# Key operand of the scores by strided transfers into a cleared buffer, further waits for the experts, and a new step sequence

## Chip, cores and metric

One core of one Trainium2 chip. The metric is the device time of a run in microseconds (us); the median of several runs is given.

## The reference

A block of a gated cross-attention transformer over 8 batches of 256 positions with 128 features, in fp32. Cut to what matters:

```python
# attention: 16 heads of 8 features
q = layernorm(x) @ Wq.T + bq;  k = ctx @ Wk.T + bk;  v = ctx @ Wv.T + bv
scores = (q @ k.T + skew(q @ Er.T)) / sqrt(8)        # causal
x = x + tanh(g_xattn) * (softmax(scores) @ v)
# mixture: 15 experts, top 3 by softmax(gate), and one shared expert of twice the width
t = layernorm(x)
a = gelu(t @ W1g.T + b1g) * (t @ W1x.T + b1x) * mult  # for each expert
x = x + tanh(g_ffn) * (sum_e comb[e] * (a_e @ W2_e.T + b2_e) + shared(t))
```

The kernel computes every expert for every token and weights with `comb`, which is zero outside the top 3. The shared expert is two further ones, so 17 in all.

## The kernel before

Everything is written out by hand for the five engines, each with its own instruction stream, and semaphores between them. One table of words, `ORDER`, lists steps as `name:batch` or `name:batch:piece` (`gate`, `up`, `down` and their kin count pairs of batches). `STEPS` is this table, and each engine walks through it and issues its own part of each step. So the place of a word decides where a step stands in the stream of each engine that has a part in it, and nothing about what it waits for. The sync engine (SP) walks through the same table and issues nearly all DMAs. Its queue serves in order: a DMA whose semaphore isn't there holds all behind it.

Attention of a batch b goes like this. `tr1`, `q`, `k`, `v` transpose and project (TensorE); `qh`/`ql` and `kh`/`kl` split q and k into a high and a low fp16 part (ScalarE and VectorE). `qstore` and `kstore` write them to `q_dram` and `k_dram`. `rep` loads q back four times over as `q_rep` (96 rows: three parts of 32). `mask` (GpSimd, eight pieces, L453) and `relm` (VectorE, two pieces, L660, into `q_rel8`) multiply `q_rep` with one-hot masks for the relative position term, and `rowm` (VectorE, two pieces, L649) builds `q_row` for the row maxima. `M` has sixteen pieces: four matmuls each (L799, L800) and a row maximum on VectorE (L696). While the experts haven't begun, the pieces use two banks in turn. `mtr`, `mT`, `mstore`, `mload` turn the maxima round through DRAM into row 96 of `q_key`. `T` has twelve score tiles: eight matmuls with the position term (L818), four with the key term (L827, 97 rows of `q_key` against `k_key`), an exponential on ScalarE (L523). `PV`, `evac`, `otr`, `norm` finish the batch.

The key operand `q_key` is what the change is about. A row of its first 96 rows holds the queries of one head in its own quarter of the columns, and zeros in the other three quarters. Before, `keys` (`load_keys`, L344 and L348) loads `q_kb`, 96 rows of 1024 fp16, 192 KB, and then `k_key`. `qkey` (VectorE, L668) makes four multiplications of `q_kb` with a 0/1 column of the selection mask `jm_s`, one for each quarter of `q_key`. The first tile of a batch waits for `key_ready`, `kkey_loaded` and `max_loaded`.

Experts work on pairs of batches: `gate` and `up` (three matmuls each, L771 to L773), `gelu` (ScalarE, L560), `mul` (VectorE: product L751 and weight L758), `hi` (ScalarE, L568), `lo` (GpSimd, L468), `down` (three matmuls). `route`, `comb`, `combT`, `wstore` and `wload` make the combination weights, store them to DRAM and load each as a broadcast `w_s`. `w1prep` and `w2prep` split the weights into two fp16 parts. `x2h` and `x2l` split the tokens.

Small banks are shared: `bank_of` says whether a transposition or projection uses the bank "front" (`acc`, before the experts begin) or "misc". Constants worked out from the table say where the experts change banks (`DRAIN_FROM`, 43) and up to which row piece two banks are used (`DUAL_ROWS`, 59).

## Time and profile before

| | us |
|---|---|
| median of 3 runs | 374.63 |
| lowest and highest | 373.06, 377.35 |
| the profiled execution | 376.45 |
| its span, first to last instruction | 374.7 |
| mean granted TensorE clock of the span | 0.974 |

The profile has 8736 instructions. Busy times of engines overlap. Waits are inferred from semaphores: an idle time is put down to the event that came last before the instruction. The granted clock is a share of TensorE's 2.4 GHz.

### The profile page before, as it was taken

The numbers are of one execution on the slowest core, as the hardware profiler recorded it, in microseconds if no ns is written. First come the engines' busy times: TensorE is split into PE (matmuls) and PEld (weight loads), VectorE is DVE, ScalarE is ACT, GpSimd is POOL, SyncE is SP. The second block draws the span as 40 slices with busy tenths as digits, with TensorE's granted clock in tenths as the row PEclk, the third lists the DMA queues.
The fourth block names the chain that finished last, engine by engine and source line by source line (L and its number), as shares of the span: only waits on it lengthen the run. The fifth ranks groups of instructions, "written<-read, shape, count | busy, mean of one in ns | idle before, by whom it ended". The sixth has DMA issues, their size and how long they took to land.

```text
span 374.7 us, 8736 instructions
## 1 busy us (share of the span) xinstructions
PE 302.0 (81%) x3300; PEld 191.2 (51%) x3300; DVE 286.2 (76%) x617; ACT 219.0 (58%) x371; POOL 195.8 (52%) x185
## 2 busy tenths in 40 slices
PE   1316579696698688998899799999998999889793
PEld 0114368575586254654565466645664654334341
DVE  3658978968798779898988787888778467776751
ACT  1200047464367268846696399768875896655551
POOL 2249940257503576769345665385347427456462
PEclk9999999999669899999999999999999999999998
DMA  4399035152244127613425066320033232054410
GB/s 98 95 242 311 3 94 125 47 173 56 60 128 127 55 53 187 160 30 45 125 59 165 11 191 149 100 59 1 23 125 96 78 80 62 17 168 102 146 24 29
DMA packets 30730, 36.51 MB, mean 97 GB/s; under 512 B 8152, under 2 KB 20356, under 8 KB 29632
## 3 DMA queue, kind: packets, MB, share of 16 engines
q1 hardware_dynamic: 29264, 35.36, 35.0%
q10 hardware_dynamic: 1424, 0.59, 0.6%
q8 instruction: 26, 0.43, 0.5%
q14 instruction: 16, 0.13, 0.1%
HBM read 31.56 MB, written 4.38 MB: 96 GB/s over the span
## 4 chain that ended last, share of the span: by engine, by line
PE 35%; DVE 27%; DMA 9%; ACT 9%; issue 8%; DVEq 6%; POOL 5%; POOLq 0%; ACTq 0%; SPq 0%
DVE work L758 5%; DVE negmax L696 5%; PE st L818 4%; PE st L827 4%; POOL work L468 3%; PE ot L842 3%; DVE work L751 3%; DVE q_rel L660 3%; DVEq L756 2%; PE rows L799 2%; DMA q_rep<-q_dram 2%; DMA w_s<-comb_dram 2%; DVE q_key L668 2%; DVE x_s L711 2%; PE up_bank L771 2%
## 5 line engine op out<-in xcount | busy, mean ns | idle before, releaser
L468 POOL TENSOR_TENSOR work<-work 128x512 f16<-128x512 f32 x68 | 85.0, 1255 | 102.8 <-ACT work L568 102.7
L453 POOL TENSOR_TENSOR q_rel<-q_rep,qm_s 96x512 f16<-96x512 f16 x64 | 78.8, 1251 | 23.9 <-PE st L827 15.8
L523 ACT ACTIVATE p_s<-st 128x512 f32<-128x512 f32 x96 | 54.4, 597 | 17.0 <-PE st L827 16.0
L758 DVE TENSOR_TENSOR work<-work,w_s 128x512 f32<-128x512 f32 x60 | 56.4, 940 | 7.6 <-DMA w_s<-comb_dram 1.9
L799 PE MATMUL rows<-er_s,q_rel 72*128 72x192 f16 (+11 forms) x198 | 37.4, 236 | 24.6 <-DVE negmax L696 16.8
L696 DVE TENSOR_REDUCE negmax<-rows 128x2 f32<-128x384 f32 (+11 forms) x99 | 43.0, 434 | 15.9 <-PE rows L800 14.6
L568 ACT CAST work<-work 128x512 f16<-128x512 f32 x68 | 41.8, 616 | 22.7 <-DVE work L758 16.3
L751 DVE SCALAR_TENSOR_TENSOR work<-up_bank,b1x_s,work 128x512 f32<-128x512 f32 x55 | 40.9, 744 | 15.6 <-ACT work L560 6.1
L560 ACT ACTIVATE work<-gate_bank,b1g_s 128x512 f32<-128x512 f32 x55 | 37.8, 687 | 21.3 <-PE gate_bank L773 18.4
L818 PE MATMUL st<-q_rel,er_s 100*128 100x64 f16 x768 | 41.5, 199 | 1.2 <-ACT p_s L523 0.9
L827 PE MATMUL st<-q_key,k_key 97*128 97x128 f16 x384 | 40.5, 230 | 1.6 <-DMA q_key<-max_dram 1.5
L799 PEld LDWEIGHTS rows<-er_s,q_rel 72*128 72x128 f16 x198 | 19.5, 103 | 42.0 <-DVE negmax L696 21.9
L818 PEld LDWEIGHTS st<-q_rel,er_s 100*128 100x128 f16 x768 | 34.8, 102 | 9.7 <-ACT p_s L523 4.4
L800 PE MATMUL rows<-k_h,q_row 128*128 128x192 f16 (+11 forms) x198 | 37.2, 235 | 0.0
L424 POOL TENSOR_TENSOR rstd<-var,half_s 128x2 f32<-128x2 f32 x16 | 12.0, 749 | 43.4 <-DVE var L587 43.4
L771 PE MATMUL acc<-work,w_h 128*128 128x512 f16 x68 | 25.8, 380 | 3.1 <-POOL work L468 1.5
L827 PEld LDWEIGHTS st<-q_key,k_key 97*128 97x128 f16 x384 | 25.3, 102 | 2.0 <-issue 1.9
L773 PE MATMUL acc<-work,w_l 128*128 128x512 f16 x68 | 25.8, 379 | 0.0
L772 PE MATMUL acc<-work,w_h 128*128 128x512 f16 x68 | 25.8, 379 | 0.0
L842 PE MATMUL ot<-p_s,v_s 128*32 128x128 f32 x768 | 24.7, 275 | 0.9 <-ACT p_s L523 0.7
L660 DVE TENSOR_TENSOR q_rel<-q_rep,rm_s 64x2048 f16<-64x2048 f16 x16 | 21.3, 1334 | 3.7 <-DMA q_rep<-q_dram 3.3
L771 PE MATMUL up_bank<-x_h,w_h 128*128 128x512 f16 x55 | 21.1, 385 | 2.4 <-DVE work L751 2.3
(133 smaller groups left out, 622.5 us busy)
## 6 DMA issues: line engine op xcount, KB each, us to landing
w_s<-comb_dram SPq DMA_DIRECT2D x60, 256.0 KB, 3.7
q_rep<-q_dram SPq DMA_DIRECT2D x8, 768.0 KB
work<-in_w1T SPq DMA_DIRECT2D x1, 2176.0 KB, 9.5
q_kb<-q_dram SPq DMA_DIRECT2D x8, 192.0 KB, 3.4
k_key<-k_dram SPq DMA_DIRECT2D x8, 192.0 KB, 3.7
work<-in_w2T SPq DMA_DIRECT2D x1, 1088.0 KB, 5.5
q_dram<-q_h SPq DMA_DIRECT2D x8, 128.0 KB, 1.9
k_dram<-k_h SPq DMA_DIRECT2D x8, 128.0 KB, 2.0
```

The lines of the kernel that those rows point to most:

```text
L453: nc.gpsimd.tensor_tensor(q_rel[0:96, b % 2, 2 * n:2 * n + 2, :].rearrange("p h (n i) -> p h n i", i=QI), q_rep[:, b % 2, 2 * n * S:(2 * n ...
L468: nc.gpsimd.tensor_tensor(act_parts[:, m % LAG, 1, :], act2[:, m % 2, :], act_parts[:, m % LAG, 0, :], ALU.subtract).then_inc(act_split, 1)
L523: nc.scalar.activation(p_s[:, half + kt, m, :], st[n % 2][:, :], ACT.Exp).then_inc(exp_ready, 1)
L560: nc.scalar.activation(gelu_s[:, m % 2, :], expert_banks(m)[0][:, :], ACT.Gelu, bias=b1g_s[:, e:e + 1]).then_inc(gelu_ready, 1)
L568: nc.scalar.copy(act_parts[:, m % LAG, 0, :], act2[:, m % 2, :]).then_inc(act_high, 1)
L696: nc.vector.tensor_reduce(negmax[:, b % 2, 2 * j:2 * j + 2], rows_bank(n)[:, :].rearrange("p (c t) -> p c t", c=2)[:, :, 0:L], AX.X, ALU.m ...
L751: nc.vector.scalar_tensor_tensor(out=act2[:, m % 2, :], in0=expert_banks(m)[1][:, :], scalar=b1x_s[:, e:e + 1], in1=gelu_s[:, m % 2, :], o ...
L758: nc.vector.tensor_tensor(act2[:, m % 2, :], act2[:, m % 2, :], w_s[:, n % WR, :], ALU.mult)\
L771: mm(out_, stat_h, mov_h, start=start, stop=False)
L799: mm(o, q_rel8[:, p, 128 * blk:128 * blk + 128], er8_s[:, u:u + L], start=(c == 0), stop=False)
L818: mm(to[:, 64 * c:64 * c + 64], er_s[0:100, u:u + 128], q_rel[:, b % 2, :, QI * blk:QI * blk + QI], start=(c == 0), stop=False)
L827: ins = mm(to[:, :].rearrange("t (n j g i) -> t n g j i", n=8, j=HG, g=G)[:, :, g], k_key[0:97, p, g, 128 * kt:128 * kt + 128], q.rearrang ...
```

## The change

- `qkey`, `q_kb`, `jm_s` and its input `key_mask` are gone. `q_key`'s 96 rows are cleared once, as 4096 fp32 per row for both buffers, by a memset on GpSimd (step `kclear`). Then for each batch `keyq` loads four times 24 rows of 1024 fp16, 48 KB, straight from `q_dram` into the quarter where they belong (every fourth row, one quarter of the columns); the zeros are never overwritten. The semaphore is `key_loaded`, 64 for four transfers.
- `keys` is split into `keyq` (the four loads) and `keyk` (`k_key`), with places of their own in the table. Each waits, from batch 2 on, until the tiles of two batches before are done.
- The q store waits for `key_loaded` and `rep_loaded` of two batches before, in place of `kb_loaded`; the context load waits also for `k_done`.
- Both halves of the first expert of a pair wait for the tokens (before only the gate half), and for the very first one both wait for the weights and maxima. The first `down` waits for the reads of the fifth q, fifth k and third v, in place of the last reader of the bank.
- `ORDER` is a new sequence of 1218 words (before 1217), and the constants are now written as numbers: `DRAIN_FROM` 43, `DUAL_ROWS` 59, `FRONT_USES`.

```diff
-stats1:0 xnT:0 ql:0 ln1:0 tr1:0 q:0 qh:0 k:0 stats1:1 kl:0 rowm:0:0 ln1:1 ql:1 mask:0:0 kh:0 tr1:1 q:1 mask:0:1
...
+tr1:0 stats1:0 q:0 ql:0 stats1:1 kl:0 xnT:0 k:0 v:0 vs:0 qstore:0 tr1:1 kstore:0 rowm:0:0 ql:1 ctx:0 q:1 relm:0:0
...
 STEPS = schedule()
-DRAIN = max(n for n, step in enumerate(STEPS) if step[0] == "T")
-DRAIN_FROM = min(EX * step[1] + step[2] for n, step in enumerate(STEPS) if step[0] == "gate" and n > DRAIN)
-FIRST_GATE = min(n for n, step in enumerate(STEPS) if step[0] == "gate")
-DUAL_ROWS = 1 + max(NMAX * step[1] + step[2] for n, step in enumerate(STEPS[:FIRST_GATE]) if step[0] == "M")
+DRAIN_FROM = 43
+DUAL_ROWS = 59
+FRONT_USES = {"tr1": 5, "q": 5, "k": 5, "v": 3}
 
 
 def shared_bank_uses():
     bank_of, before, last = {}, {}, {"front": None, "misc": None}
-    for n, step in enumerate(STEPS):
+    for step in STEPS:
         if step[0] in ("tr1", "q", "k", "v", "tr2", "lg", "comb", "mtr", "yback"):
-            name = "front" if step[0] in ("tr1", "q", "k", "v") and n < FIRST_GATE else "misc"
+            name = "front" if step[1] < FRONT_USES.get(step[0], 0) else "misc"
             bank_of[step], before[step] = name, last[name]
             last[name] = step
-    return bank_of, before, last["front"]
-
-
-BANK_OF, BEFORE, LAST_FRONT = shared_bank_uses()
+    return bank_of, before
+
+
+BANK_OF, BEFORE = shared_bank_uses()
 
 
 def flamingo_block(nc, x, ctxT, g_xattn, g_ffn, wqT, bq, wkT, bk, wvT, bv, erw, er_mask, q_onehot, q_mask,
-                   er8, er8_mask, q_onehot8, q_mask8, head_mask, key_mask, gateT,
+                   er8, er8_mask, q_onehot8, q_mask8, head_mask, gateT,
                    w1T, b1x, b1g, mult, w2T, b2, identity, out):
     with ExitStack() as ctx:
         def sb(name, shape, dt=F32):
...
         v_s = sb("v_s", [128, 2, NT, H, 32])
 
         q_rep = sb("q_rep", [96, 2, H * S], F16)
-        q_kb, jm_s = sb("q_kb", [96, G * S], F16), sb("jm_s", [96, HG])
         q_rel = sb("q_rel", [100, 2, H, S], F16)
         q_rel8 = sb("q_rel8", [72, 2, H * S], F16)
         q_key = sb("q_key", [128, 2, H * S], F16)
...
         q_stored, k_stored = [sem(f"q_stored{p}") for p in range(2)], [sem(f"k_stored{p}") for p in range(2)]
         rep_loaded, kkey_loaded, max_loaded = ([sem(f"{name}{p}") for p in range(2)]
                                                for name in ("rep_loaded", "kkey_loaded", "max_loaded"))
-        kb_loaded = sem("kb_loaded")
+        keys_cleared, key_loaded = sem("keys_cleared"), [sem(f"key_loaded{p}") for p in range(2)]
         out_stored = sem("out_stored")
 
         half_ready, gains_loaded, gains_ready, wq_scaled = (
...
         q_done, q_high, q_ready, k_done, k_high, k_ready, v_done, v_ready = (
             sem("q_done"), sem("q_high"), sem("q_ready"), sem("k_done"), sem("k_high"), sem("k_ready"),
             sem("v_done"), sem("v_ready"))
-        rel_ready, row_ready, rel8_ready, key_ready = (sem("rel_ready"), sem("row_ready"), sem("rel8_ready"),
-                                                     sem("key_ready"))
+        rel_ready, row_ready, rel8_ready = sem("rel_ready"), sem("row_ready"), sem("rel8_ready")
         rows_done, max_ready, mtr_done, mT_ready = sem("rows_done"), sem("max_ready"), sem("mtr_done"), sem("mT_ready")
         st_done, exp_ready = sem("st_done"), sem("exp_ready")
         pv_done, o_ready, otr_done, norm_ready = sem("pv_done"), sem("o_ready"), sem("otr_done"), sem("norm_ready")
...
 
         x_view = x.rearrange("b (t p) d -> p b t d", p=128)
         out_view = out.rearrange("b (t p) d -> p b t d", p=128)
-        N_SP, N_ATTN, N_MOE = 6, 4, 6
+        N_SP, N_ATTN, N_MOE = 5, 4, 6
 
         def bank_read(use):
             kind, n = use
...
                 p = b % 2
                 sp.wait_ge(q_ready, b + 1)
                 if b >= 2:
-                    sp.wait_ge(kb_loaded, 16 * (b - 1))
+                    sp.wait_ge(key_loaded[p], 64 * (b // 2))
+                    sp.wait_ge(rep_loaded[p], 16 * (b // 2))
                 sp.dma_start(q_dram[p, 0:2].transpose([1, 0, 2]),
                              q_h[:, p, :].unsqueeze(1).broadcast_to((128, 2, S))).then_inc(q_stored[p], 16)
                 sp.dma_start(q_dram[p, 2], q_l[:, p, :]).then_inc(q_stored[p], 16)
...
                              k_h[:, p, :].unsqueeze(1).broadcast_to((128, 2, S))).then_inc(k_stored[p], 16)
                 sp.dma_start(k_dram[p, 1], k_l[:, p, :]).then_inc(k_stored[p], 16)
 
+            def load_key_queries(b):
+                p = b % 2
+                sp.wait_ge(q_stored[p], 32 * (b // 2 + 1))
+                if b == 0:
+                    sp.wait_ge(keys_cleared, 1)
+                if b >= 2:
+                    sp.wait_ge(st_done, NTILE * (b - 1))
+                image = q_dram[p].rearrange("c (r g) s -> (c r) (g s)", g=G)
+                for j in range(HG):
+                    sp.dma_start(q_key[j:96:HG, p, j * G * S:(j + 1) * G * S], image[j::HG]).then_inc(key_loaded[p], 16)
+
             def load_keys(b):
                 p = b % 2
-                if b:
-                    sp.wait_ge(key_ready, b)
-                sp.dma_start(q_kb[:, :], q_dram[p].rearrange("c (r g) s -> (c r) (g s)", g=G)).then_inc(kb_loaded, 16)
                 sp.wait_ge(k_stored[p], 32 * (b // 2 + 1))
                 if b >= 2:
                     sp.wait_ge(st_done, NTILE * (b - 1))
...
             sp.dma_start(bq_s[:, :], bq).then_inc(wq_loaded, 16)
             sp.dma_start(hm_s[:, :], head_mask).then_inc(attn_loaded, 16)
             sp.dma_start(rm_s[:, :], q_mask8).then_inc(attn_loaded, 16)
-            sp.dma_start(jm_s[:, :], key_mask).then_inc(attn_loaded, 16)
             sp.dma_start(qm_s[:, :], q_mask).then_inc(attn_loaded, 16)
             sp.dma_start(er_f[:, :], erw).then_inc(attn_loaded, 16)
             sp.dma_start(er8_f[:, :], er8).then_inc(attn_loaded, 16)
...
                     store_k(b)
                 if name == "rep":
                     load_rep(b)
-                if name == "keys":
+                if name == "keyq":
+                    load_key_queries(b)
+                if name == "keyk":
                     load_keys(b)
                 if name == "xrest":
                     load_x(2, B, x_loaded)
                 if name == "ctx" and b + 2 < B:
+                    sp.wait_ge(k_done, b + 1)
                     sp.wait_ge(v_ready, b + 1)
                     load_ctx(b + 2)
                 if name == "wconst":
...
                     if b:
                         pool.wait_ge(tr1_done, b)
                     normalise(b, xn, mv, rstd, rstd1_ready, centred1, xn1_ready)
+                if name == "kclear":
+                    nc.gpsimd.memset(q_key[0:96, :, :].rearrange("p r c -> p (r c)").bitcast(F32), 0.0)\
+                        .then_inc(keys_cleared, 1)
                 if name == "mask":
                     n = step[2]
                     if n == 0:
...
                     nc.vector.tensor_tensor(to, q[:, 16 * c:16 * c + 16],
                                             rm_s[:, :].unsqueeze(1).unsqueeze(1).broadcast_to((64, 16, H, RI)),
                                             ALU.mult).then_inc(rel8_ready, 1)
-                if name == "qkey":
-                    dve.wait_ge(kb_loaded, 16 * (b + 1))
-                    if b >= 2:
-                        dve.wait_ge(st_done, NTILE * (b - 1))
-                    for c in range(HG):
-                        ins = nc.vector.tensor_scalar(q_key[0:96, b % 2, c * G * S:(c + 1) * G * S], q_kb[:, :],
-                                                      jm_s[:, c:c + 1], None, ALU.mult)
-                    ins.then_inc(key_ready, 1)
                 if name == "kl":
                     if b >= 2:
                         dve.wait_ge(k_stored[b % 2], 32 * (b // 2))
...
                     mm(to[:, 64 * c:64 * c + 64], er_s[0:100, u:u + 128],
                        q_rel[:, b % 2, :, QI * blk:QI * blk + QI], start=(c == 0), stop=False)
                 if k == 0:
-                    pe.wait_ge(key_ready, b + 1)
+                    pe.wait_ge(key_loaded[p], 64 * (b // 2 + 1))
                     pe.wait_ge(kkey_loaded[p], 16 * (b // 2 + 1))
                     pe.wait_ge(max_loaded[p], 16 * (b // 2 + 1))
                 q0 = 128 * half + 32 * m
...
                 m, r = EX * i + e, i % 2
                 to = expert_banks(m)[half]
                 before = same_banks_before(m)
-                if m == 0 and half == 0:
+                if m == 0:
                     pe.wait_ge(experts_split, EX)
                     pe.wait_ge(max_ready, DUAL_ROWS)
-                if e == 0 and half == 0:
+                if e == 0:
                     pe.wait_ge(x2_ready, 2 * i + 2)
                 if before is None:
                     pe.wait_ge(exp_ready, NTILE * B)
...
                     if i:
                         pe.wait_ge(yT_ready, i)
                     else:
-                        pe.wait_ge(*bank_read(LAST_FRONT))
+                        pe.wait_ge(q_ready, FRONT_USES["q"])
+                        pe.wait_ge(k_ready, FRONT_USES["k"])
+                        pe.wait_ge(v_ready, FRONT_USES["v"])
                 pe.wait_ge(act_split, m + 1)
                 three(acc[:, :], w2_h[:, e, :], w2_l[:, e, :], act_parts[:, m % LAG, 0, :],
                       act_parts[:, m % LAG, 1, :], start=(e == 0), stop=False).then_inc(down_done, 1)
```

How the sequence moves instructions, at three places. In these rows L696 and L699 are the row maximum, L649 and L660 of the new kernel `q_row`, L660 and L671 the `q_rel8` piece; a name in brackets is the semaphore waited for.

VectorE, from row maximum 11 of batch 0 on. Before (the first row is v_s, ahead of maximum 11):

```order
L685 TENSOR_TENSOR v_s<-acc,bv_s 128x32x8 [waits consts_ready,v_done]
L696 TENSOR_REDUCE negmax<-rows 128x2 [waits rows_done]
L696 TENSOR_REDUCE negmax<-gate_bank 128x2 [waits rows_done]
L696 TENSOR_REDUCE negmax<-rows 128x2 [waits rows_done]
L668 TENSOR_SCALAR q_key<-q_kb,jm_s 96x1024 [waits kb_loaded]
L668 TENSOR_SCALAR q_key<-q_kb,jm_s 96x1024 x3
L696 TENSOR_REDUCE negmax<-gate_bank 128x2 [waits rows_done]
L660 TENSOR_TENSOR q_rel<-q_rep,rm_s 64x2048 [waits rep_loaded1]
L696 TENSOR_REDUCE negmax<-rows 128x2 [waits rows_done]
L696 TENSOR_REDUCE negmax<-gate_bank 128x2 [waits rows_done]
```

After (the first row is maximum 11):

```order
L699 TENSOR_REDUCE negmax<-rows 128x2 [waits rows_done]
L699 TENSOR_REDUCE negmax<-gate_bank 128x2 [waits rows_done]
L699 TENSOR_REDUCE negmax<-rows 128x2 [waits rows_done]
L699 TENSOR_REDUCE negmax<-gate_bank 128x2 [waits rows_done]
L660 TENSOR_TENSOR q_row<-q_h,hm_s 128x2048 [waits q_high,attn_loaded]
L699 TENSOR_REDUCE negmax<-rows 128x2 [waits rows_done]
L671 TENSOR_TENSOR q_rel<-q_rep,rm_s 64x2048 [waits rep_loaded1]
L699 TENSOR_REDUCE negmax<-gate_bank 128x2 [waits rows_done]
L699 TENSOR_REDUCE negmax<-rows 128x2 [waits rows_done]
L699 TENSOR_REDUCE negmax<-gate_bank 128x2 [waits rows_done]
```

The four q_key operations are gone from between the row maxima 13 and 14 (two rows here, the second standing for three), and the v_s step has moved ahead of the first maximum. A q_row piece has come in behind maximum 14.

Sync queue, the loads for the first tiles of batch 0. Before, ahead of the load of q of batch 1, and later around the maxima:

```order
L328 DMA q_rep<-q_dram 96x1x4096 [waits q_stored0]
L344 DMA q_kb<-q_dram 96x1024
L348 DMA k_key<-k_dram 96x1024 [waits k_stored0]
L318 DMA q_dram<-q_h 128x2x256 [waits q_ready]
L320 DMA q_dram<-q_l 128x256
```

and

```order
L384 DMA work<-in_w1T 128x4352
L390 DMA max_dram<-max_row 32x16x8 [waits mT_ready]
L307 DMA c_s<-in_ctxT 128x256 [waits v_ready]
L396 DMA q_key<-max_dram 1x4096 [waits max_stored]
L318 DMA q_dram<-q_h 128x2x256 [waits kb_loaded,q_ready]
```

After, around the maxima:

```order
L392 DMA work<-in_w1T 128x4352
L398 DMA max_dram<-max_row 32x16x8 [waits mT_ready]
L354 DMA k_key<-k_dram 96x1024 [waits k_stored0]
L347 DMA q_key<-q_dram 24x1024 [waits keys_cleared,q_stored0]
L347 DMA q_key<-q_dram 24x1024 x3
L404 DMA q_key<-max_dram 1x4096 [waits max_stored]
L334 DMA k_dram<-k_h 128x2x256 [waits k_ready]
L336 DMA k_dram<-k_l 128x256
L316 DMA q_dram<-q_h 128x2x256 [waits rep_loaded0,key_loaded0,q_ready]
```

The q_kb load and k_key stood right behind q_rep; now k_key and the four q_key loads (two rows, the second stands for three) come behind the store of the maxima, and the four wait for the clear. The context load has moved from behind that store to ahead of the first q_rep.

Sync queue, around the second store of combination weights (pair 1). Before:

```order
L318 DMA q_dram<-q_h 128x2x256 [waits kb_loaded,q_ready]
L320 DMA q_dram<-q_l 128x256
L344 DMA q_kb<-q_dram 96x1024 [waits key_ready]
L348 DMA k_key<-k_dram 96x1024 [waits st_done,k_stored1]
L328 DMA q_rep<-q_dram 96x1x4096 [waits rel8_ready,rel_ready,q_stored0]
L401 DMA comb_dram<-combT 15x512 [waits combT_ready]
L409 DMA w_s<-comb_dram 128x512 [waits act_ready,comb_stored]
```

After:

```order
L347 DMA q_key<-q_dram 24x1024 [waits st_done,q_stored1]
L347 DMA q_key<-q_dram 24x1024 x3
L409 DMA comb_dram<-combT 15x512 [waits combT_ready]
L316 DMA q_dram<-q_h 128x2x256 [waits rep_loaded0,key_loaded0,q_ready]
L318 DMA q_dram<-q_l 128x256
L417 DMA w_s<-comb_dram 128x512 [waits act_ready,comb_stored]
L417 DMA w_s<-comb_dram 128x512 [waits act_ready]
L326 DMA q_rep<-q_dram 96x1x4096 [waits rel8_ready,rel_ready,q_stored0]
```

The store of the weights stood behind the q store and the q_rep load of batch 6; now it is ahead of both.

GpSimd gets one instruction more, the memset. It stands behind the sixth mask of batch 0, and the normalisation of batch 2, before behind all eight masks, is now behind the fourth.

## Rows read from the trace of the kernel before

**Rows 1.** The page's part 1: busy us (share of the span) x instructions.

```profile
PE 302.0 (81%) x3300; PEld 191.2 (51%) x3300; DVE 286.2 (76%) x617; ACT 219.0 (58%) x371; POOL 195.8 (52%) x185
```

**Rows 2.** Busy time by stage: stretch, its length, each engine, granted clock, DMA share, GB/s.

```profile
0.00:45.00 45.00, 15.76 (x85) 9.27 (x86) 30.45 (x55) 4.84 (x10) 24.99 (x28) 1.00 0.57 155
45.00:128.00 83.00, 66.44 (x1006) 54.16 (x1005) 70.27 (x192) 43.63 (x97) 31.18 (x36) 0.91 0.36 96
128.00:284.00 156.00, 141.60 (x1653) 89.73 (x1652) 130.07 (x268) 115.02 (x176) 93.21 (x84) 0.99 0.34 90
284.00:375.00 91.00, 78.19 (x565) 38.04 (x563) 55.42 (x103) 55.46 (x88) 46.46 (x40) 0.99 0.29 82
```

**Rows 3.** Groups of instructions: busy, mean ns, idle before, what ended it.

```profile
L799 PE MATMUL rows<-er_s,q_rel 72*128 72x192 f16 (+11 forms) x198 | 37.4, 236 | 24.6 <-DVE negmax L696 16.8
...
L668 DVE TENSOR_SCALAR q_key<-q_kb,jm_s 96x1024 f16<-96x1024 f16 x32 | 16.5, 576 | 0.0
```

**Rows 4.** Waits: who waited for what, us in total, times, longest.

```profile
PE gate_bank L799 <- DVE negmax L696: 8.8, 5, 3.9
```

**Rows 5.** The chain of waits: start us, us, what.

```profile
16.86 7.08 DMA q_rep<-q_dram
...
52.44 0.43 PE st L818 x8
...
52.86 0.43 PE st L827 x4
...
134.00 2.09 DMA q_key<-max_dram
```

**Rows 6.** Timeline of VectorE (DVE): start us, us, instruction, count, idle before.

```profile
25.62 0.19 DVE L696 TENSOR_REDUCE negmax<-rows 128x2 f32<-128x32 f32 x1 [0.44 <-PE rows L800]
...
37.35 4.39 DVE L668 TENSOR_SCALAR q_key<-q_kb,jm_s 96x1024 f16<-96x1024 f16 x4
...
44.22 0.67 DVE L696 TENSOR_REDUCE negmax<-gate_bank 128x2 f32<-128x512 f32 x1
...
52.36 0.42 DVE L737 TENSOR_TENSOR w_l<-work,w_h 128x256 f16<-128x256 f32 x1
...
64.77 1.66 DVE L668 TENSOR_SCALAR q_key<-q_kb,jm_s 96x1024 f16<-96x1024 f16 x4
...
156.05 2.16 DVE L668 TENSOR_SCALAR q_key<-q_kb,jm_s 96x1024 f16<-96x1024 f16 x4
```

**Rows 7.** GpSimd's (POOL's) masks in the timeline, and all 64 (min/median/max ns).

```profile
24.02 12.00 POOL L453 TENSOR_TENSOR q_rel<-q_rep,qm_s 96x512 f16<-96x512 f16 x8 [8.04 <-DMA q_rep<-q_dram]
...
37.89 10.71 POOL L453 TENSOR_TENSOR q_rel<-q_rep,qm_s 96x512 f16<-96x512 f16 x8
...
L453 POOL TENSOR_TENSOR q_rel<-q_rep,qm_s x64: 1031/1038/2074, 24.0 to 285.9; 96x512 f16<-96x512 f16 x64
```

**Rows 8.** Timeline, a memset on VectorE and a two-operand pass on GpSimd.

```profile
7.04 1.76 DVE L629 MEMSET v_s<- 128x2048 f32 x1 [0.38 <-issue]
...
36.63 0.61 POOL L428 TENSOR_TENSOR xn<-x_s,mv 128x256 f32<-128x256 f32 x1
```

**Rows 9.** Timeline of the sync queue (SPq): start us, us, DMA.

```profile
46.30 0.34 SPq L390 DMA_DIRECT2D max_dram<-max_row  x1
...
48.91 0.25 SPq L396 DMA_DIRECT2D q_key<-max_dram  x1
...
184.34 0.79 SPq L328 DMA_DIRECT2D q_rep<-q_dram  x1
...
192.22 0.34 SPq L401 DMA_DIRECT2D comb_dram<-combT  x1
```

**Rows 10.** The q_kb tile: its DMA issues (min/median/max ns), and time to landing.

```profile
L344 SPq DMA_DIRECT2D q_kb<-q_dram x8: 320/432/517, 17.8 to 233.6; - x8
...
DMA to landing us min/median/max: 2.3/3.4/6.9
```

**Rows 11.** Timeline of VectorE, the q_rel8 piece of batch 6.

```profile
200.92 1.22 DVE L660 TENSOR_TENSOR q_rel<-q_rep,rm_s 64x2048 f16<-64x2048 f16 x1
```

169 lines of the change are left out of this document (84 added, 85 removed).

## The prediction

> **What bounds the kernel now.** I read the page first, then the busy time by stage, the groups of instructions, the waits, the chain of waits, and last the timelines of VectorE, GpSimd and the sync queue. No engine is full: TensorE is busy for 81% of the span and VectorE for 76% [rows 1]. The stages say more [rows 2]. Up to 45 us TensorE works 15.76 us and everything hangs on latencies: the first query projection, its store to DRAM, the load of q_rep (7.08 us in the chain [rows 5]), then the sixteen row-maximum pieces of batch 0. From 45 to 128 us VectorE is busy 70.27 of 83 us (85%) and TensorE 66.44 (80%), at a granted clock of 0.91 of 2.4 GHz. From 128 to 284 us TensorE is the fuller one: 141.60 of 156 us (91%) against 130.07 (83%). After 284 us VectorE has room and TensorE works 78.19 of 91 us.
>
> So VectorE counts early and TensorE late. Where VectorE holds TensorE is seen in the group of row scores (L799): of its 24.6 us of idle time, 16.8 end with a row maximum L696 [rows 3]; another 8.8 us end the same way in the other bank [rows 4]. These 25.6 us are about what a lighter VectorE can give back there.
>
> In the first stage the four q_key operations of batch 0 stand between its maxima 13 and 14 and take 4.39 us [rows 6].
>
> **Part 1: the 32 q_key operations go from VectorE.** They are busy 16.5 us in all [rows 3], but their price differs [rows 6]: in batch 0 four take 4.39 us, 1.10 each, while GpSimd runs its masks (L453) [rows 7]; in batch 1 four take 1.66, 0.42 each; in batch 4 again 2.16. I count 4.4 in the first stage, three times 1.66 = 5.0 from 45 to 128 us (batches 1 to 3), and 16.5 - 4.4 - 5.0 = 7.1 after that.
>
> The Trainium skill, SBUF — State Buffer, section "Who interferes with whom", says that a VectorE operation in a two-port mode, tensor_scalar among them, and a GpSimd instruction lock each other out for a whole instruction. The trace agrees with 1.10 against 0.42 us. By that rule the masks should win as well, as what blocked them is gone; the eight of batch 0 took 1.5 us each, against 1.04 in the middle of all 64, and the sum leaves that out.
>
> First stage. The first maximum starts at 25.62 us, the sixteenth ends at 44.9 [rows 6]; VectorE has only short gaps between, so its work is the time. The new order drops the four operations (-4.4) and one v_s (-0.4), adds one k_l (+0.5), and keeps the same number of q_row, q_rel8 and statistics pieces there: -4.3. But the context load of batch 2 now stands ahead of q_rep on the sync queue and waits for v_s of batch 0: one VectorE step (0.4) and one issue (0.4) more, +0.8. I take -3.6 (rounded), the sixteenth maximum ending at 41.3. The better end is -4.4, with q_rep not delayed; the worse one is the bad end of part 2.
>
> 45 to 128 us: 5.0 us less of VectorE, where it is busy 85% and TensorE 80%. Between the sixteenth maximum of batch 0 and that of batch 3 the steps are otherwise nearly those of before (two k_l fewer, one product fewer, one q_row more): work moved, not saved. Neither end has a row of its own; as neither engine is the bound alone I take half, -2.5; ends 0 and -5.0.
>
> 128 to 284 us: 7.1 us less, where TensorE is busy 91%. I take a fifth, -1.5, ends 0 and -7.1, inside the 25.6 us above. After 284 us nothing is removed: 0, plus or minus 2 for the new sequence.
>
> **Part 2: the clear, the four loads and their wait.** The clear writes 4096 fp32 per partition on GpSimd; no row has such a memset. Lower end: VectorE's memset of 2048 fp32 takes 1.76 us, so 3.5. Upper end: GpSimd's two-operand pass over 256 fp32 takes 0.61 us [rows 8], 2.4 ns an element, so 9.8. I take 4, near the row of the same kind of instruction. It stands behind six masks and one normalisation. From q_rep at 24.8 us: four masks of 1.5 us; then the wait for the statistics of batch 2, behind the eighth maximum on VectorE, to about 34; 1.9 us of normalisation (36.02 to 37.89 before [rows 7]); two masks. The clear starts at about 38.9, ends at 42.9, and the last two masks end at 45.9.
>
> On the sync queue the four loads stand behind the store of the maxima and k_key and ahead of the load of the maxima. Behind their wait are queued that load, the k store of batch 1, and the q store and q_rep of batch 2; who waits for these is TensorE's first score tile, and much later batch 2. An issue costs 0.43 us and a landing 3.4, at most 6.9, by q_kb's rows [rows 10]: operand there at 42.9 + 1.7 + 3.4 = 48.0. The maxima are stored at about 43.4 (before: 46.30, 1.4 us behind the last one; now two more row pieces are ahead), their load can go 2.6 us later as before (48.91 [rows 9]), at 46.0, and lands 2.1 us after that [rows 5]: 48.1. TensorE reaches the tile behind row piece 10 of batch 1 instead of 8. Before, 44.9 to 52.44 [rows 5] are 7.5 us; one k_l goes and two maxima, one weight split and the gate's split come before it, three steps net of about 0.4 us like the split at 52.36 [rows 6]: 8.7, so 50.0. All of part 2 is there by then: cost 0, hidden by batch 1's row pieces. The bad end is a clear of 9.8 and a landing of 6.9: the tile's key part at 38.9 + 9.8 + 1.7 + 6.9 = 57.3 instead of 52.86, +4.4 in place of -3.6. The cover is lost from about 6 us of clear. Batches 1 to 7: 3 more issues each, 21 x 0.43 = 9 us on a queue that mostly waits, with loads well ahead of their tiles: 0.
>
> The Trainium skill, DMA: Bandwidth & Descriptors, section "Rules for kernel authors", speaks against this part: small transfers are to be joined, and below 64 KB one mostly pays overhead. Here 192 KB become four of 48. With its fixed cost of some 2 us each, one after another, the operand would come 8 us behind the clear, at 50.9, 0.9 us late; by the rows issues are 0.43 us apart and landings overlap. So its rule would make the sum -6.7.
>
> **Part 3: the other waits.** The q store now also waits for q_rep of two batches before, whose masks are done by then; the context load waits for k_done, ahead of v on TensorE; the up half of the first expert waits for tokens, behind a gate half that waits for them; the down projection waits for three evictions long past. Each 0, hidden by the wait already there; without that cover one eviction, about 0.5 us. The dropped load of the selection mask frees a queue that then waits for the first queries: 0.
>
> **Sum.** -3.6 - 2.5 - 1.5 + 0 = -7.6 us. The profiled execution took 376.45 us, 374.7 of them span; the median of the three runs is 374.63, 0.5% less. From the profiled one this gives 368.9, from the median 367.0. I predict 367.0.
>
> **Rivals.**
> (a) TensorE takes up all the later relief, and only the first stage stays: 374.6 - 3.6 = 371. For it: 91% busy after 128 us, and three products more stand behind the last maximum. Against it: the 25.6 us.
> (b) VectorE was the bound nearly throughout: -4.4 - 5.0 - 5 = -14.4, 360. For it: its share up to 128 us. Against: TensorE would have to fit 66.4 busy us into some 74.
> (c) The sync queue blocks, and the kernel is slower. It serves in order, and the new sequence puts blocked entries first: the second store of the combination weights now stands ahead of q store and q_rep of batch 6, and the four loads of batch 3 (which wait for all tiles of batch 1) ahead of k_key of batch 2. Before, q_rep of batch 6 went at 184.34, 7.9 us ahead of that store at 192.22 [rows 9]. Now it follows the store, the q store, its landing and two weight issues: about 196, and with 7.08 us it lands at 203. The q_rel8 piece that reads it stood at 200.92 on VectorE [rows 11]: 2 us late in the old place, but that place has moved behind more of batch 5. It decides once the weights come some 8 us later against that piece than now planned; such a place then costs 4 us, and three of them turn -7.6 into +4.4: 379. Against it: several would have to miss together with their consumers fixed.
> (d) The new operand is the first tile's wait (part 2's bad end): +4.4 - 2.5 - 1.5, about 375.
>
> The clock is open too: 45 to 128 us was granted 0.91. If that repeats nothing changes; at 1.00 there, up to 83 x 0.09 = 7 us of TensorE time come free, which (b) would need.
>
> **Chances.** Forecast (364 to 370.9) 0.46; (b) 0.14; (a) 0.18; (d) 0.07; (c) 0.15. Faster by over 1%, below 370.9: the forecast and (b), 0.60. Within 1%, about what a measurement of this kernel can tell from no change: (a) and (d), 0.25. Slower: (c), 0.15. The range for 8 in 10 goes from (b) to just under (c), 360 to 378.
>
> **What would show it.** Right: no q_key operation on VectorE and its busy time near 270 us; the sixteenth maximum of batch 0 ending near 41 us; the first tile near 50; a clear of 3.5 to 6 us; less than 25.6 us of TensorE waiting for maxima; TensorE busy unchanged near 302. Wrong: the first tile waiting for q_key's loads; a gap on VectorE ahead of a q_rel8 piece that ends with q_rep, near 200 us; batch 3's last maximum no earlier than 124 us.

## The result, and the profile after

The changed kernel takes 355.29 us (median of 4 runs, 353.57 to 359.73), the kernel before 374.01 (373.06 to 377.35): a ratio of 0.947, 95% interval 0.939 to 0.955. The forecast was 367.0 us with a range of 360 to 378, so the gain of 18.7 us is two and a half times the 7.6 foretold, and the time lies below the range. The ratio is of the means, without the changed kernel's slowest run, 359.73 us, which is also its profiled one, 1.2% above the median. Where that matters, the trace of e4 stands beside it below: the same kernel but for two places on the sync queue, 355.64 us, profiled at 356.36.

Part 1 of its page, busy us and share of the span:

```profile
PE 302.7 (85%) x3300; PEld 192.5 (54%) x3300; DVE 273.0 (76%) x585; ACT 215.5 (60%) x369; POOL 201.3 (56%) x186
```

Against [rows 1], TensorE's work is the same and VectorE's is 13.2 us less. The removed operations had 16.5 us, so others take more in all, and not each: the 60 operations of VectorE that apply the combination weights (in `mul`, `work<-work,w_s`) take 49.8 us instead of 56.4, since 6 of them instead of 15 last over 1.2 us (the median is 0.69). The span fell from 374.7 to 357.9 us, so what went is time in which TensorE stood idle: 374.7 - 302.0 = 72.7 us before, 357.9 - 302.7 = 55.2 after. Where it went is read by cutting both runs at the same points of the program. I take the start of the sixteenth row maximum of batch 0, of batch 3 and of batch 7. Busy time by stretch, first the kernel before (columns as in [rows 2]):

```profile
0.00:44.20 44.20, 15.59 (x80) 9.12 (x80) 29.76 (x54) 4.37 (x9) 24.19 (x27) 1.00 0.58 158
44.20:128.10 83.90, 66.72 (x1007) 54.41 (x1007) 71.06 (x194) 44.10 (x98) 32.08 (x37) 0.91 0.36 95
128.10:283.20 155.10, 140.70 (x1648) 89.15 (x1647) 129.28 (x267) 114.95 (x176) 92.31 (x83) 0.99 0.35 91
283.20:374.70 91.50, 78.99 (x571) 38.51 (x568) 56.11 (x104) 55.53 (x89) 47.26 (x41) 0.99 0.29 82
```

and the changed one:

```profile
0.00:38.90 38.90, 16.37 (x82) 9.71 (x82) 23.31 (x50) 4.84 (x10) 18.31 (x21) 1.00 0.63 173
38.90:116.90 78.00, 67.15 (x1002) 55.60 (x1003) 68.50 (x180) 41.90 (x95) 41.45 (x43) 0.89 0.37 100
116.90:265.80 148.90, 135.68 (x1597) 85.64 (x1594) 123.97 (x248) 109.50 (x168) 93.97 (x84) 0.99 0.32 91
265.80:357.90 92.10, 83.52 (x623) 41.50 (x621) 57.26 (x111) 59.24 (x96) 47.53 (x40) 0.99 0.32 93
```

The second and the third stretch of e4:

```profile
39.20:114.80 75.60, 66.19 (x1002) 54.95 (x1003) 66.88 (x179) 42.08 (x95) 42.21 (x43) 0.89 0.40 103
114.80:262.40 147.60, 134.36 (x1596) 84.56 (x1594) 124.06 (x247) 109.55 (x168) 94.05 (x84) 1.00 0.33 91
```

The second number of a row is the length, the third TensorE's work; their difference is its idle time. The four stretches changed by -5.3, -5.9, -6.2 and +0.6 us; in e4, nearer to a usual run, by -5.0, -8.3, -7.5 and +0.7. In the first two the work is the same within 0.8 us and idle time went (28.6 to 22.5, and 17.2 to 10.9). The third is different: idle time hardly fell (14.4 to 13.2), 5.0 us of work left it, and 4.5 us of work came into the last stretch, which is only 0.6 us longer because its idle time fell from 12.5 to 8.6. The new sequence moves expert products behind the last row maximum, where TensorE has room for them: of the 204 pieces `gate`, `up` and `down`, 104 stand ahead of it in the table, before 109.

The new parts themselves, in the timelines of GpSimd and of the sync queue, and in the list of q_key's own DMAs (min/median/max ns, first and last start):

```profile
36.15 3.51 POOL L454 MEMSET q_key<- 96x4096 f32 x1
39.62 6.99 POOL L464 TENSOR_TENSOR q_rel<-q_rep,qm_s 96x512 f16<-96x512 f16 x5
```

```profile
41.50 0.34 SPq L398 DMA_DIRECT2D max_dram<-max_row  x1
41.88 0.49 SPq L354 DMA_DIRECT2D k_key<-k_dram  x1
42.48 2.98 SPq L347 DMA_DIRECT2D q_key<-q_dram  x4
45.50 0.41 SPq L404 DMA_DIRECT2D q_key<-max_dram  x1
```

```profile
L347 SPq DMA_DIRECT2D q_key<-q_dram x32: 690/702/1262, 42.5 to 237.6; - x32
```

The clear takes 3.51 us, the four issues 2.98. Nobody waits for them: the first tile's key part starts at 50.04 us, and TensorE's list of waits has no q_key load in it. Its rows for the maxima, in the same list, answer to [rows 3, 4]:

```profile
PE rows L802 <- DVE negmax L699: 14.1, 21, 2.1
...
PE gate_bank L802 <- DVE negmax L699: 4.4, 3, 2.2
```

18.5 us instead of 25.6. These waits, on which the forecast rested, gave 7.1 us of the 17.5 us of idle time that went (in e4 they are 17.2 us).

### The profile page after: what moved, and what is told of

The parts are those of the page before. It is cut to its first block, busy times and chain, and to the rows that moved or that the text cites. A ratio compares the mean times of both kernels' runs of the same rounds, so it can differ in the third digit from the quotient of the medians.

```text
span 357.9 us, 8738 instructions
## 1 busy us (share of the span) xinstructions
PE 302.7 (85%) x3300; PEld 192.5 (54%) x3300; DVE 273.0 (76%) x585; ACT 215.5 (60%) x369; POOL 201.3 (56%) x186
## 4 chain that ended last, share of the span: by engine, by line
PE 44%; DVE 24%; issue 7%; ACT 7%; DVEq 6%; POOL 5%; DMA 4%; SPq 0%; POOLq 0%; ACTq 0%
PE st L821 5%; PE st L830 5%; DVE negmax L699 4%; PE ot L845 4%; POOL work L479 3%; DVE work L761 3%; PE rows L802 3%; DVE work L754 3%; DVEq L759 3%; DVE x_s L714 3%; DVE q_rel L671 2%; DMA q_rep<-q_dram 2%; PE rows L803 2%; DVE q_row L660 2%; PE acc L774 2%
## 5 line engine op out<-in xcount | busy, mean ns | idle before, releaser
L464 POOL TENSOR_TENSOR q_rel<-q_rep,qm_s 96x512 f16<-96x512 f16 x64 | 79.8, 1267 | 20.8 <-PE st L830 11.7
L534 ACT ACTIVATE p_s<-st 128x512 f32<-128x512 f32 x96 | 55.0, 597 | 20.1 <-PE st L830 19.3
L802 PE MATMUL rows<-er_s,q_rel 72*128 72x192 f16 (+11 forms) x198 | 38.2, 240 | 20.5 <-DVE negmax L699 14.1
L699 DVE TENSOR_REDUCE negmax<-rows 128x2 f32<-128x384 f32 (+11 forms) x99 | 42.9, 434 | 16.3 <-PE rows L803 15.5
L761 DVE TENSOR_TENSOR work<-work,w_s 128x512 f32<-128x512 f32 x60 | 49.8, 830 | 6.1 <-issue 0.4
L579 ACT CAST work<-work 128x512 f16<-128x512 f32 x68 | 41.6, 615 | 20.4 <-DVE work L761 10.7
L821 PE MATMUL st<-q_rel,er_s 100*128 100x64 f16 x768 | 41.6, 199 | 0.6 <-ACT p_s L534 0.4
L821 PEld LDWEIGHTS st<-q_rel,er_s 100*128 100x128 f16 x768 | 35.6, 102 | 9.3 <-ACT p_s L534 3.3
L802 PEld LDWEIGHTS rows<-er_s,q_rel 72*128 72x128 f16 x198 | 19.6, 105 | 39.1 <-DVE negmax L699 25.2
L803 PE MATMUL rows<-k_h,q_row 128*128 128x192 f16 (+11 forms) x198 | 38.1, 240 | 0.0
L432 POOL TENSOR_TENSOR rstd<-var,half_s 128x2 f32<-128x2 f32 x16 | 11.5, 717 | 38.8 <-DVE var L598 38.8
L774 PE MATMUL acc<-work,w_h 128*128 128x512 f16 x68 | 25.8, 380 | 1.7 <-POOL work L479 1.5
L776 PE MATMUL acc<-work,w_l 128*128 128x512 f16 x68 | 25.8, 379 | 0.0
L830 PEld LDWEIGHTS st<-q_key,k_key 97*128 97x128 f16 x384 | 25.5, 103 | 0.1
L671 DVE TENSOR_TENSOR q_rel<-q_rep,rm_s 64x2048 f16<-64x2048 f16 x16 | 22.0, 1376 | 4.4 <-DMA q_rep<-q_dram 4.3
L660 DVE TENSOR_TENSOR q_row<-q_h,hm_s 128x2048 f16<-128x2048 f16 x16 | 23.8, 1486 | 0.0
```

Of the source, the lines that this page charges most:

```text
L464: nc.gpsimd.tensor_tensor(q_rel[0:96, b % 2, 2 * n:2 * n + 2, :].rearrange("p h (n i) -> p h n i", i=QI), q_rep[:, b % 2, 2 * n * S:(2 * n ...
L534: nc.scalar.activation(p_s[:, half + kt, m, :], st[n % 2][:, :], ACT.Exp).then_inc(exp_ready, 1)
L579: nc.scalar.copy(act_parts[:, m % LAG, 0, :], act2[:, m % 2, :]).then_inc(act_high, 1)
L699: nc.vector.tensor_reduce(negmax[:, b % 2, 2 * j:2 * j + 2], rows_bank(n)[:, :].rearrange("p (c t) -> p c t", c=2)[:, :, 0:L], AX.X, ALU.m ...
L761: nc.vector.tensor_tensor(act2[:, m % 2, :], act2[:, m % 2, :], w_s[:, n % WR, :], ALU.mult)\
L802: mm(o, q_rel8[:, p, 128 * blk:128 * blk + 128], er8_s[:, u:u + L], start=(c == 0), stop=False)
```

## Experiments

"The new operand" is below the clear, the four loads and no q_key operation on VectorE; "the new sequence" is the new ORDER. M0 to M7 are the starts of the sixteenth maximum of batches 0 to 7 in a trace.

### Each half alone: e1 and e13

e1 keeps the sequence of before and changes the operand.

```diff
 ORDER of before
-keys:b            +keyq:b keyk:b
-qkey:b
 ln1:1             +kclear:0 behind it
 waits of gate/up halves as before (m == 0 and half == 0, e == 0 and half == 0)
```

> The new key operand (clear, four loads, no q_key operation on VectorE) with the old step sequence; the clear stands behind the normalisation of batch 1, where GpSimd idled. Theory A (VectorE's 16.5 us were nearly all on the path): 358 to 362 us, ratio to before 0.96 to 0.97, and the sequence adds the rest. Theory B (the sequence brought most of the 18.7 us, the relief is worth my forecast's 7 us or less): 367 to 371, ratio 0.98 to 0.99. Theory C (the two need each other: the old sequence can't use the relief): within 1% of 374.

Measured: 373.46 us (10 runs), ratio 0.997, interval 0.994 to 1.000. The 13.6 us of VectorE work that it takes away move the end by 1 us at most: theory C. M0 comes at 40.6 instead of 44.2 us and M1 at 63.8 instead of 69.2, 5.4 us early. But M2 and M3 (92.8 and 124.9 us against 95.3 and 128.1) stand only about 3 us early. Of the 2.9 us lost from M1 to M2, 1.9 are TensorE's own work: 355 matmuls take 20.96 us at a granted clock of 0.88 instead of 19.05 at 1.00. The median keeps about 1 us.

e13 is the other half: the new sequence and its further waits for the experts, with the operand of before. The waits of the q store and of the context load are those of before.

```diff
 ORDER of the changed kernel
-keyq:b keyk:b     +keys:b (keys:0 behind rep:0)
-kclear:0          +qkey:b before M:0:13, M:2:0, M:2:14, M:3:14, M:4:12, M:5:9, M:6:10, M:7:9
```

> The sequence of the changed kernel, with the key operand of the kernel before: q_kb and k_key loads, four VectorE operations per batch (placed in each batch's row-maximum pieces, behind the load of their q_kb and ahead of the batch's first score tile), no clear, no q_key loads. The other half of e1, which had the new operand in the old sequence and took 373.5, 1 us less than before. Theory I (interaction: the new sequence wins time only with VectorE relieved, as e2 and e8 say, where 18 to 26 us of work put back into it cost 26 to 35): 16.5 us of work at 1.3 to 1.5 us each on top of 355.3, so 374 to 381, no better than before. Rival P (the parts add up: the sequence is worth 17 us by itself and the operand 1): 355 to 359.

Measured: 396.5 us (396.04 to 399.94), ratio 1.061, interval 1.053 to 1.069. That is 22.6 us slower than before, above the 374 to 381 of theory I as well. Its groups on VectorE tell part of why:

```profile
L666 DVE TENSOR_SCALAR q_key<-q_kb,jm_s 96x1024 f16<-96x1024 f16 x32 | 24.1, 809 | 10.5 <-DMA q_kb<-q_dram 10.4
```

The 32 operations take 24.1 us here, not 16.5 [rows 3], and stand idle another 10.4 us for their q_kb load, a wait that my placing of them brought in. If those 10.4 us came off one for one, 386 would remain, 12 more than before; at 1.5 us for each, the dearest price found below, 381. The rest of the placing (operations of 24.1 us instead of 16.5, and where the q_kb loads stand on the sync queue) was not varied, so how much the sequence loses by itself stays open. TensorE's list of waits shows what it does to the row maxima:

```profile
PE rows L797 <- DVE negmax L694: 37.0, 24, 7.9
```

So the parts don't add: the operand alone gives 0 to 1 us, the sequence alone, with this placing, loses, both together give 18.7.

### Work put back: e2, e3, e8

A step `pad` of four operations of the same kind and shape as the removed ones, on tiles of its own, with a drain behind each.

```diff
+if name == "pad":
+    for c in range(HG):
+        own(nc.vector.tensor_scalar(pad_out, pad_in (broadcast), bv_s[0:96, c:c + 1], None, ALU.mult))
 ORDER: pad:b before M:0:13, M:1:13, M:2:5, M:3:6, M:4:10, M:5:9, M:6:10, M:7:9
```

e2 is the changed kernel with it, e3 the kernel e1 with it, e8 the changed kernel with it in batches 1 to 7 alone. The pads compute nothing that is used.

> The changed kernel with 32 VectorE multiplications of 96x1024 fp16 that nobody needs, four each at the old neighbours (ahead of row maximum 14 of batches 0 and 1, and so on), each followed by a drain. It gives VectorE's time back and leaves the rest. Theory A: 369 to 373 us, the saving of e1 undone. Theory B: 358 to 363. Theory C: 368 to 374, as the new sequence is worth little once VectorE is full.

> e1 with the same 32 multiplications at the same places as the q_key operations had. All theories: like the kernel before, 372 to 378 us (ratio 0.995 to 1.01). If it is above 378, the drains or the four loads cost something that e2 must be read with; below 370, the place of the loads and the missing wait on them is itself worth something.

> e2 (390.3) without the four multiplications of batch 0, which took 8.1 us there as GpSimd's clear and masks shut VectorE out. Seven groups of 2.15 to 3.4 us, about 16.5 us of VectorE's time, stay. Theory D (in the new sequence VectorE's time is on the path nearly one to one): 371 to 375. If the late part of the loss in e2 came from the first 9 us being carried and growing: 362 to 368.

Measured: e2 390.25 us (ratio 1.040, 1.031 to 1.048), e3 380.28 (1.015, 1.010 to 1.019), e8 381.62 (1.020, 1.013 to 1.028). The pads' rows in e2, e3 and e8:

```profile
L677 DVE TENSOR_SCALAR pad_out<-pad_in,bv_s 96x1024 f16<-96x1024 f16 x32 | 26.5, 828 | 1.9
```

```profile
L678 DVE TENSOR_SCALAR pad_out<-pad_in,bv_s 96x1024 f16<-96x1024 f16 x32 | 18.1, 566 | 1.9
```

```profile
L677 DVE TENSOR_SCALAR pad_out<-pad_in,bv_s 96x1024 f16<-96x1024 f16 x28 | 17.7, 633 | 1.7
```

All three lie above what every theory gave them. e3 is even 6 us slower than the kernel before, whose q_key operations it imitates; its expectation said that above 378 the drains or the four loads cost something. e1 has the loads and isn't slower, so it is the pads: they are busy 18.1 us instead of 16.5, their drains leave 1.9 us idle, and what else they cost wasn't tested. So the prices below are for pads with drains, not for q_key operations, and what counts is the difference between the two sequences.

In the old sequence 18.1 us of work cost 380.28 - 373.46 = 6.8 us, 0.4 us for each. In the new one 26.5 us cost 35 (1.3 each) and 17.7 cost 26.3 (1.5 each). e8's loss against e4 grows all along: the sixteenth maximum of batches 1, 3, 5 and 7 ends 2.3, 8.1, 17.1 and 25.5 us later, the end 25.8. That is why the sum failed: the new sequence is one in which VectorE's work up to the last maximum is on the path, and it pays only with a VectorE without the q_key operations. More than the work itself can be lost, as e8's third stretch shows, against [rows 2] and the 0.99 above:

```profile
123.00:289.00 166.00, 142.88 (x1617) 90.71 (x1619) 135.28 (x264) 110.14 (x169) 94.56 (x84) 0.94 0.31 83
```

TensorE's granted clock is 0.94 there. Its gaps for the maxima (19.6 us in this stretch, the longest 6.0) come with a lower clock, and its own work grows: it does the same matmuls and is busy for 309.2 instead of 302.7 us in all (300.5 in e4).

### The sync queue: e4, e10, e9, e11

e4 tests the place of rival (c): the q store and q_rep of batch 6 go ahead of the second store of the combination weights.

```diff
-wstore:1 qstore:6 wload:1:0 wload:1:1 rep:6
+qstore:6 rep:6 wstore:1 wload:1:0 wload:1:1
```

> The changed kernel, with the q store and the q_rep load of batch 6 ahead of the second store of combination weights on the sync queue, as before the change. My rival (c) said that the blocked store ahead of them can hold VectorE's q_rel8 piece. If it does: 1 to 4 us less than the changed kernel, 351 to 354. If the queue has slack there: the same within 0.5%.

Measured: 355.64 us, ratio 0.947 (0.939 to 0.955), as the changed kernel. That place costs nothing. As its profiled execution lies near its median, it is the better trace to compare cuts with: M0 to M7 at 39.2, 59.0, 87.0, 114.8, 154.5, 191.4, 225.8 and 262.4 us.

e10 puts one blocked entry into the changed kernel. In the sequence of before the key loads of batch 2, which wait for every tile of batch 0, stand ahead of the store of batch 1's maxima; in the new one they stand behind that store and load.

```diff
 ORDER of the changed kernel
-mstore:1 ... mload:1 ... keyq:2 ... keyk:2
+keyq:2 keyk:2 mstore:1 ... mload:1
```

> The changed kernel with the block put in: the four q_key loads and k_key of batch 2 ahead of the store of the maxima of batch 1, as in the sequence of before. They wait for the last tile of batch 0 (64.3 us) and take some 3.5 us of issues, so the store goes at about 68 instead of 63.2 and the first tile of batch 1 comes at about 73.5 instead of 70.2. Theory Q: most of these 3 to 5 us stay to the end: 358.5 to 360.5. Rival S: other steps fill the time and it's regained within two batches: 354.5 to 357, as 355.3.

Measured: 362.01 us (361.06 to 363.67), ratio 0.967 (0.961 to 0.974): 6.7 us of the gain are gone, more than theory Q asked for. Its sync queue:

```profile
62.47 2.97 SPq L346 DMA_DIRECT2D q_key<-q_dram  x4
65.55 0.45 SPq L353 DMA_DIRECT2D k_key<-k_dram  x1
66.04 0.43 SPq L397 DMA_DIRECT2D max_dram<-max_row  x1
66.57 0.43 SPq L303 DMA_DIRECT2D c_s<-in_ctxT  x1
69.45 0.23 SPq L403 DMA_DIRECT2D q_key<-max_dram  x1
```

and TensorE's timeline at batch 1's first tile:

```profile
71.21 0.58 PE L829 MATMUL st<-q_key,k_key 97*128 97x128 f16 x4 [4.45 <-DMA q_key<-max_dram]
```

The same store goes at 61.46 us in e4, the first tile's key part is at 66.22, and M2 comes at 87.0 instead of 91.9. The delay stays: M3, M5 and M7 are 4.1, 5.6 and 5.7 us later than in e4, the end 5.7.

e9 takes the same block out of e1, and e11 out of the kernel before.

```diff
 ORDER of before (e9: of e1)
-keys:2 (keyq:2 keyk:2) M:2:0 ... mstore:1 ... mload:1
+M:2:0 ... mstore:1 ... mload:1 keys:2 (keyq:2 keyk:2)
```

> The kernel of e1 (new key operand, sequence of before) with one thing moved on the sync queue: the four q_key loads and k_key of batch 2, which wait for all score tiles of batch 0, go behind the store and the load of the maxima of batch 1 instead of ahead of them. In e1 the sixteenth maximum of batch 1 starts at 63.8 us, the maxima go to DRAM at 66.5 and their load at 69.3, and the first tile's key part starts at 71.15 after 1.13 us of waiting for it. Theory Q (this block swallows VectorE's relief in the old sequence): store near 65.2, first tile of batch 1 near 69.5 instead of 71.8, and a good part of it kept: 368 to 371. Rival S (no single entry of the queue holds it; the order of all engines' steps between batches 1 and 3 does): the first tile moves by 1.5 us at most and is given back; 372.5 to 374, as e1's 373.5.

> The kernel before with its q_kb and k_key loads of batch 2 behind the store and load of the maxima of batch 1. Before, those loads were issued at 66.46 and 67.31 us and the maxima of batch 1 were there only for a store at 70.56, so nothing was held up. Theories Q and S both: no change, 373.5 to 375.5. A gain of over 2 us would say that the queue costs even with the operations on VectorE, and that e1 and this edit simply add.

Measured: e9 372.52 us (10 runs, 0.995, 0.991 to 0.999), e11 376.21 (10 runs, 1.002, 0.998 to 1.006). In e9 the store does go at 65.05 instead of 66.48 and the load at 67.53 instead of 69.32, yet the medians differ by 0.9 us, and the intervals of e9 and e1 overlap. That speaks for rival S: in the old sequence the block isn't what holds the kernel back. What does isn't shown. e9's trace has M2 1.4 and M3 3.1 us ahead of e1's, but its profiled execution (370.65 us) lies 1.9 below its median and e1's (374.37) 0.9 above. e11 shows no gain, as both theories said (0.7 us above their 373.5 to 375.5), since before the maxima were no earlier than the loads. So the block is worth 7 us in the new sequence, and nothing that can be measured in the old one.

### Where along the program the sequence pays: e5, e6, e7, e12, e14

Each follows one sequence up to a step and the other one from there; all have the new operand and, as e1, the waits of before for the gate and up halves.

```diff
 ORDER
+ the new sequence's steps up to M:1:15 (e5), M:2:15 (e12), M:3:15 (e6) or M:6:15 (e14),
+ then all remaining steps in the order of before;  e7: the old one up to M:3:15, then the new
```

> New key operand; the new sequence's words up to the last row piece of batch 1, then the remaining steps in their old order. Measured so far: old sequence throughout 373.5, new throughout 355.3. At batch 1's last maximum the new sequence leads by 4 to 5 us in the profiles. Theory S (each section saves for itself and the lead is carried to the end): 368 to 370. Theory I (the old rest is bound by something that takes the lead back): 372 to 375.

> The sequence of the changed kernel up to the last row-maximum piece of batch 2, the rest in the order of before; new key operand throughout. e5 (up to batch 1's last maximum) took 373.9 and e6 (up to batch 3's) 362.5, so 11.4 us are won by the sequence between these two points. Theory Q (the gain is the hand-over from batch 1's maxima to its tiles, that is at the very start of this stretch): most of it is there already, 363 to 367. Rival S (it builds up over both batches, by how TensorE's pieces are mixed): half of it or less, 368 to 373.

> As before with the cut behind the last row piece of batch 3, where the experts begin; the lead there is 8 to 10 us. Theory S: 363 to 366. Theory I: 370 to 375. If it comes near 356, the front alone holds the gain.

> The reverse: old order up to the last row piece of batch 3, the new one from there. Theory S: 373.5 less what the new sequence gains after that piece (6.6 to 8), so 364 to 367. Theory I: above 369, for the new rest needs the early lead.

> The new sequence up to the last row-maximum piece of batch 6, the rest in the order of before. e6 (up to batch 3's) took 362.5, the full one 355.3. In the traces batch 6's last maximum starts at 231.3 in e6 and 225.8 us in e4 (5.5 earlier), and from batch 7's on both need 92 us. Theory W (TensorE's idle time between the maxima is filled by moving expert products over batch boundaries, most of it by batch 6): 356 to 358.5. Rival: what counts is the last stage, where TensorE works 83.6 of 92 us in the new and 79.3 in the old order: 360 to 362.5.

Measured (ratio, interval): e5 373.88 us (0.998, 0.994 to 1.002), e12 367.65 (0.980, 0.972 to 0.988), e6 362.5 (0.970, 0.962 to 0.977), e14 362.72 (0.968, 0.960 to 0.976), e7 369.69 (0.989, 0.982 to 0.995).

e5 went as theory I said. It has M1 at 58.9 us, 4.9 ahead of e1's 63.8, but M2 at 93.3 against 92.8. Part of that lead is work not yet done: the new order has 6 of batch 0's 12 score tiles ahead of M1, the old one all 12. With batch 2 in the new order (e12) M2 comes at 86.6 and 6.2 us stay; with batch 3 (e6) another 5.2, in a stretch M2 to M3 of 27.9 instead of 31.0 us where TensorE's idle time falls from 5.4 to 1.4. Of e12's two theories neither fits alone: some of the 11.4 us come with batch 2 and some with batch 3. The shares are rough, as the intervals of e12 and e6 overlap; by the ratios it is 7.0 and 3.7 us.

The late part is plainest between M4 and M5: that stretch is 36.8 to 36.9 us in the traces of the changed kernel, e4, e7, e10 and e14, which have the new order there, and 41.1 to 41.6 in those of before, e1, e5, e6, e9 and e12, which have the old, with 2.3 us less of TensorE's work and about as much less idle time.

e14 went against theory W. At M6 it is as early as e4 (224.8 and 225.8 us), yet it ends no earlier than e6. The last two stretches, M6 to M7 and M7 to the end, of e14:

```profile
224.80:269.40 44.60, 37.79 (x462) 24.44 (x463) 32.03 (x75) 32.22 (x49) 21.16 (x20) 1.00 0.18 55
269.40:361.10 91.70, 79.38 (x570) 38.27 (x568) 56.23 (x104) 55.67 (x89) 47.00 (x41) 1.00 0.29 82
```

and of e4:

```profile
225.80:262.40 36.60, 32.75 (x408) 20.30 (x407) 29.62 (x68) 26.09 (x40) 20.62 (x20) 1.00 0.11 35
262.40:354.60 92.20, 83.56 (x623) 41.52 (x621) 57.28 (x111) 59.28 (x96) 47.55 (x40) 0.99 0.33 94
```

The old order wants 5.0 us more of TensorE's work done before M7 and has 3.0 us more of idle time beside it there (6.8 against 3.9); from M7 to the end both take 92 us, whether that holds 79.4 or 83.6 us of work. So it counts how much work is put behind M7. But e14 had a lead of 6.5 us over e6 at M6 and gave it back in the next stretch, and owed work explains only a part: e6 has the old order there as well, with 36.7 us of work and 2.1 of idle time in 38.8 us. The 4.7 us more of idle time in e14 may come from the cut itself, where two orders meet that weren't made for each other; no run tells the two apart, so theory W isn't refuted.

e6 came 0.5 us below the 363 to 366 of its theory S, and e7 stayed above 369, as its theory I said: its new second half is worth 3.8 us behind an old first half, and 7.2 us behind a new one (e6 against the changed kernel).

## Why the prediction was wrong, step by step

**The step that failed** is the treatment of the new sequence: "for the new sequence" the sum has 0, plus or minus 2, with the argument from 45 to 128 us that work is "moved, not saved". VectorE's relief and the sequence were priced one by one, as if they added. e1 and e13 show that they don't: relief alone gives 0 to 1 us where the sum had 7.6, the sequence alone loses 22.6 (part of it through my placing), both together gain 18.7. The question should have been what order VectorE's room allows, not what its operations cost in the old one.

**First stage, -3.6.** The terms add up to -3.5. The changed kernel gains 5.3 (5.0 in e4), and the sixteenth maximum ends at 39.6, not 41.3. Of the 0.8 us for the context load ahead of q_rep only 0.4 appeared (the masks start at 24.41 against 24.02 before), and VectorE's work in the stretch up to M0 fell by 6.4 us (6.0 in e4), where the forecast had 4.3. That e1 measures -3.6 (M0 44.2 to 40.6) is partly luck: the v_s, k_l and context load of this term aren't in it. So is the first tile, foretold for 50.0 us and begun at 49.6, with its key part at 50.04: the way to it from the sixteenth maximum is some 10 us instead of 8.7, and the maximum came 1.7 us earlier.

**45 to 128 us, -2.5.** Measured -5.9 between M0 and M3 (-8.3 in e4). The relief in it is worth nothing in the old order (e1 is 3.6 us ahead at M0 and 3.2 at M3). The sequence is worth it, and one place on the sync queue is a condition for it: undone, it costs 6.7 us (e10), though made alone in the old order it gives nothing (e9). I looked at that very pattern in rival (c), blocked entries ahead of ready ones, but searched only the new sequence for it, and not the old one for a block that goes away. In the trace of before it can't be seen: there the maxima come late enough that the blocked loads don't delay them (e11). It can be read from the order of the queue alone, by asking what stands ahead of the store once the maxima are early.

**128 to 284 us, -1.5, and the rest 0.** Measured -6.2 and +0.6 (-7.5 and +0.7 in e4). The forecast took a fifth of 7.1 us out of 25.6 us of waits. Only 1.2 us of idle time went in that stretch; 5.0 us of work left it, and 4.5 us more is done behind M7, in idle time of the last stretch. Work moved is a gain where it moves from a full stretch into one with room: 91 us with 78 us of work in [rows 2] was that room. The forecast saw that three products more stand behind the last maximum, but counted that for rival (a) only; the sum gave it no term.

**Part 2, cost 0: right,** with sizes off. The clear is 3.51 us, the lower bound, and starts at 36.15 and not 38.9, since GpSimd has the statistics of batch 2 by 32.26 us and not at about 34. An issue takes 0.70 us, not 0.43; 4 x 0.7 is still inside the cover. By the Trainium skill, DMA: Bandwidth & Descriptors, section "Rules for kernel authors", transfers of 48 KB ought to be joined; here no wait of any engine ends with one of the 32 loads, and its -6.7, which takes the four fixed costs one after another, is further off than the -7.6.

**Rivals.** (a), TensorE takes up the later relief, describes e1 well and the change not at all. (b) came nearest in number (360), but its mechanism, that VectorE was the bound nearly throughout, is what e1 refutes; only in the new sequence is VectorE's work on the path (e2, e8). (c) had a real mechanism, but at other places and with the other sign: e4 finds the one at q_rep of batch 6 free of cost, and the one ahead of k_key of batch 2 wasn't tried alone. (d) didn't occur. The clock stayed as it was (0.89 against 0.91 up to M3) and gave nothing.

**The signs.** Every sign of being right came true or nearly so: no q_key operation on VectorE and 273.0 us of work there, the maximum at 39.6 us, the tile at 50, a clear of 3.51 us, 18.5 us of waits for maxima, TensorE busy 302.7 us. But they tested the operand and the first stage: e1, with the old sequence, has them too (272.6 us, 41.3 us, 49.0 us, a clear, 20.1 us, 303.5 us). Only one sign of being wrong looked further: batch 3's last maximum is at 124.9 us in e1 and at 116.9 in the changed kernel, against the 124 named.

**Left open:** what holds the old sequence back when neither VectorE nor the block does; how much of e14's last stretch is owed work; which steps of batch 3 save the time between e12 and e6, and what e13 would take with the q_key operations placed so that none waits for its load.
